# One block of every scanned chunk summed over its states on the vector engine, with the PSUM banks dealt out anew

### What is the reference?

```python
dA = jnp.exp(jnp.einsum('bld,dn->bldn', dt, A))
dBu = jnp.einsum('bld,bln->bldn', dt * u, Bm)

def step(hc, inp):
    dA_t, dBu_t, C_t = inp
    hc = dA_t * hc + dBu_t
    y_t = jnp.einsum('bdn,bn->bd', hc, C_t)
    return (hc, y_t)
...
y = jnp.transpose(ys, (1, 0, 2)) + u * D
y = y * jax.nn.silu(z)
out = jnp.einsum('bld,dm->blm', y, W_out)
```

### Which lines change?

The fourth block of each chunk (`b` = 3) no longer goes through `evacuate` and `add_back`. Its sum over the states is kept in SBUF (`y_last`), untransposed: it starts as `u*D` (`start_last` on PE, `y_start` on ACT), DVE adds `C * p_ht` once per state (`sum_last`), and PE transposes the whole once per chunk (`turn_last`). `p_y` so needs three banks, and `p_ht` gets two, used by blocks in turn; the gate is cut in two. Seven kinds of small operations on 128x4 elements (`shift_of`, `front_var`, `front_scale`) go from DVE to POOL, `add_skip` cuts its columns at bank borders, and many pieces of the other stages move by a step or a few.

```diff
-        p_y = ps("p_y", [P, KJ, CT])
+        p_y = ps("p_y", [P, KJ * SB * P])
         p_da = ps("p_da", [P, 2, CT])
-        p_ht = ps("p_ht", [P, DI])
+        p_ht = ps("p_ht", [P, 2, DI])
         p_m = ps("p_m", [P, CT])
...
+            def shift_of(mean, r, ready, part, part_done, dst, done, c):
+
+                wait(eng, s[ready], c, lambda i: i + 1)
+                eng.tensor_tensor(part, mean, r, ALU.mult).then_inc(s[part_done], 1)
+                wait(eng, s[part_done], c, lambda i: i + 1)
+                eng.tensor_tensor(dst, part, minus[:, :], ALU.mult).then_inc(s[done], 1)
...
                 wait(eng, s["fwd_done"], c, lambda i: NS * CB * i + CB * n + b + 1)
-                wait(eng, s["ret_done"], c, lambda i: NS * CB * i + CB * (n - 1) + b + 1)
-                eng.activation(hs[:, b, :], p_ht[:, :], ACT.Copy, scale=c_t[:, par, b, n:n + 1]).then_inc(s["evac_done"], 1)
+                wait(eng, s["ret_done"], c, lambda i: NS * SB * i + SB * (n - 1) + b + 1)
+                eng.activation(hs[:, b, :], p_ht[:, b % 2, :], ACT.Copy, scale=c_t[:, par, b, n:n + 1]).then_inc(s["evac_done"], 1)
...
+            def y_start(c, par):
+                wait(eng, s["y_first"], c, lambda i: i + 1)
+                wait(eng, s["y3_mm"], c, lambda i: i - 1)
+                eng.activation(y_last[:, par, :], p_m[:, :], ACT.Copy).then_inc(s["y_copied"], 1)
...
-                        if n == 0:
+                        if b < SB and n == 0:
                             if run["back"]:
                                 evacuate(back, 1 - par, NS - 1, b)
-                        elif run["main"]:
+                        elif b < SB and run["main"]:
                             evacuate(main, par, n - 1, b)
...
-            def gate(c, par, j):
...
+            def sum_last(c, par, n):
+
+                wait(eng, s["fwd_done"], c, lambda i: NS * CB * i + CB * (n + 1))
+                if n == 0:
+                    wait(eng, s["y_copied"], c, lambda i: i + 1)
+                else:
+                    wait(eng, s["stt_done"], c, lambda i: NS * i + n)
+                eng.scalar_tensor_tensor(out=y_last[:, par, :], in0=p_ht[:, (CB - 1) % 2, :], scalar=c_t[:, par, CB - 1, n:n + 1],
+                                         in1=y_last[:, par, :], op0=ALU.mult, op1=ALU.add).then_inc(s["stt_done"], 1)
+
+            def gate_first(c, par):
+                wait(eng, s["ret_done"], c, lambda i: NS * SB * (i + 1))
+                wait(eng, s["sz_done"], c, lambda i: i + 1)
+                wait(eng, s["o_mm"], c, lambda i: 2 * i)
+                eng.tensor_tensor(yg[:, :, 0:SB * P], p_y[:, :].rearrange("p (j t) -> p j t", j=KJ), sz[:, par, :, 0:SB * P],
+                                  ALU.mult).then_inc(s["gate_a"], 1)
+
+            def gate_last(c, par):
+                wait(eng, s["y3_mm"], c, lambda i: i + 1)
+                eng.tensor_tensor(yg[:, :, SB * P:CT], p_m[:, :].rearrange("p (j t) -> p j t", j=KJ), sz[:, par, :, SB * P:CT],
+                                  ALU.mult).then_inc(s["gate_b"], 1)
...
                         if run["main"]:
                             scan(main, n, j)
+                        if j == 0:
+                            if n <= 1:
+                                if run["back"]:
+                                    sum_last(back, 1 - par, NS - 2 + n)
+                            elif run["main"]:
+                                sum_last(main, par, n - 2)
...
                 if b == 0:
                     wait(eng, s["scan_done"], c, lambda i: NS * KJ * i + KJ * (n + 1))
-                wait(eng, s["evac_done"], c, lambda i: NS * CB * i + CB * n + b)
+                if b == 1:
+                    wait(eng, s["stt_done"], c, lambda i: NS * i + n)
+                else:
+                    wait(eng, s["evac_done"], c, lambda i: NS * SB * i + SB * n + max(b - 1, 0))
                 for j in range(KJ):
-                    mm = eng.transpose(p_ht[:, j * P:(j + 1) * P], h[:, n % 2, j, b * P:(b + 1) * P], ident[:, :])
+                    mm = eng.transpose(p_ht[:, b % 2, j * P:(j + 1) * P], h[:, n % 2, j, b * P:(b + 1) * P], ident[:, :])
                 mm.then_inc(s["fwd_done"], 1)
...
+            def start_last(c):
+
+                wait(eng, s["u_done"], c, lambda i: i + 1)
+                wait(eng, s["z_copied"], c, lambda i: KJ * (i + 1))
+                for j in range(KJ):
+                    mm = eng.matmul(p_m[:, j * P:(j + 1) * P], u[:, j, SB * P:CT], skip_diag[:, j, :], start=True, stop=True)
+                mm.then_inc(s["y_first"], 1)
+
+            def turn_last(c, par, after):
+                wait(eng, s["stt_done"], c, lambda i: NS * (i + 1))
+                if after:
+                    wait(eng, s["u_copied"], after, lambda i: KJ * (i + 1))
+                else:
+                    wait(eng, s["lg_done"], c, lambda i: i)
+                    wait(eng, s["y_copied"], c, lambda i: i + 1)
+                for j in range(KJ):
+                    mm = eng.transpose(p_m[:, j * P:(j + 1) * P], y_last[:, par, j * P:(j + 1) * P], ident[:, :])
+                mm.then_inc(s["y3_mm"], 1)
...
-            def convolve(c, j, k):
+            def convolve(c, j, k, back):
                 if k == 0:
                     wait(eng, s["u_copied"], c, lambda i: KJ * (i + 1))
+                    if j == 0 and back:
+                        wait(eng, s["gate_b"], back, lambda i: i + 1)
```

More of the change, by code:

```diff
@@ L24 @@
 CB = 4
+SB = CB - 1
 CT = CB * P
@@ L86, in sandwich @@
         gu_d = nc.dram_tensor("gu_d", (E * P, 2 * KD * 2 * FF), F32, kind="Internal").ap()
+        carriers = {n: sem(n) for n in ("sp_carrier", "pe_carrier", "dve_carrier", "pool_carrier")}
         ident = sb("ident", [P, P])
         logits = sb("logits", [P, NB, E])
-        mamba(nc, ctx, t, scan_b, x1_d, xn_d, logits, ident)
+        mamba(nc, ctx, carriers, t, scan_b, x1_d, xn_d, logits, ident)
         units = sb("units", [P, 2, NU], I32)
@@ L150, in mamba @@
         h_last = sb("h_last", [P, NS, KJ])
-        hs = sb("hs", [P, CB, DI])
+        hs = sb("hs", [P, SB, DI])
+        y_last = sb("y_last", [P, 2, DI])
+        minus = sb("minus", [P, CB])
         xb = sb("xb", [P, CB, DM])
@@ L372, in body @@
                             first_norm(back, (9, 10, 11, 13).index(g))
-                        if run["front"] and g == 27:
+                        if run["front"] and g == 29:
                             keep_halo(front)
+                        if run["pre"] and g == 34:
+                            front_var(at)
+                        if run["pre"] and g == 40:
+                            front_scale(at)
                         if run["pre"] and g in (45, 46, 47, 49):
@@ L377, in body @@
                         if run["back"] and g in (41, 42, 43):
+                            if g == 41:
+                                shift_of(m_mv[:, :, 0], m_r[:, :], "m_rs", m_mr[:, :], "m_mrs", m_nb[:, :], "m_nbs", back)
                             x1_norm(back, g - 41)
@@ L382, in body @@
                         if run["back"] and g in (53, 54):
+                            if g == 53:
+                                shift_of(n_mv[:, :, 0], n_r[:, :], "n_rs", n_mr[:, :], "n_mrs", n_nb[:, :], "n_nbs", back)
                             xn_norm(back, 2 * (g - 53))
                             xn_norm(back, 2 * (g - 53) + 1)
-                        if run["front"] and g in (55, 57):
-                            dt_times_u(front, 1 - par, (g - 55) // 2)
+                        if run["front"] and g in (57, 59):
+                            dt_times_u(front, 1 - par, (g - 57) // 2)
             steps(eng, body)
@@ L455, in z_copy @@
                 if j == 0:
-                    wait(eng, s["gate_done"], c, lambda i: KJ * (i - 1))
+                    wait(eng, s["gate_b"], c, lambda i: i - 1)
                 eng.activation(sz[:, par, j, :], p_m[:, :], ACT.Copy).then_inc(s["z_copied"], 1)
@@ L514, in body @@
                                 u_copy(front, (g - 4) // 2)
-                            if g in (14, 18, 22, 26):
-                                conv_copy(front, (g - 14) // 4)
-                            if g == 38:
+                            if g in (15, 19, 23, 27):
+                                conv_copy(front, (g - 15) // 4)
+                            if g == 39:
                                 xd_copy(front)
-                            if g == 39:
+                            if g == 40:
                                 c_copy(front, 1 - par)
[L521 to L526, removed]
-                        if n == 0:
+                            if g in (41, 42, 43, 44):
+                                dt_split(front, 1 - par, g - 41)
+                            if g in (46, 48, 50, 52):
+                                z_copy(front, 1 - par, (g - 46) // 2)
+                            if g == 54:
+                                y_start(front, 1 - par)
```

(104 more changed lines are left out.)

134 lines of the change are left out of this document (54 added, 80 removed).

### What does the profiler show before the change?

How to read it: one execution, slowest core, us unless ns; L and a number is a source line. 1 busy time by engine, 2 the same in 40 slices (tenths; PEclk the granted TensorE clock), 3 DMA queues, 4 the chain that set the end, 5 groups by cost and what they waited for, 6 DMA issues and landing times. The chain is left out here.

```text
span 4488.7 us, 61670 instructions
## 1 busy us (share of the span) xinstructions
PE 3376.7 (75%) x18268; PEld 2586.6 (58%) x18269; DVE 2483.5 (55%) x2951; ACT 2353.9 (52%) x4073; POOL 2668.0 (59%) x1944
## 2 busy tenths in 40 slices
PE   5888788878878877888787442009999999999930
PEld 1556556555555655565555321008888888888830
DVE  1666666666666666666667651005555555555534
ACT  3776776767767767767776310004444444444410
POOL 1566656665666666667657466755666666666630
PEclk8998898888888988988898755559999999999965
DMA  1111111111111111111111298656666666666644
GB/s 49 34 38 43 48 38 43 43 42 42 37 43 43 43 39 48 39 43 43 43 34 43 86 321 240 194 193 177 171 184 175 171 174 184 174 171 175 180 93 150
DMA packets 249908, 463.76 MB, mean 103 GB/s; under 512 B 16712, under 2 KB 196048, under 8 KB 239456
## 3 DMA queue, kind: packets, MB, share of 16 engines
q1 hardware_dynamic: 162720, 356.57, 25.2%
q0 software_dynamic: 53184, 71.08, 9.5%
q10 hardware_dynamic: 33792, 33.56, 2.7%
HBM read 335.02 MB, written 126.12 MB: 103 GB/s over the span
## 5 line engine op out<-in xcount | busy, mean ns | idle before, releaser
L641 DVE TENSOR_TENSOR_SCAN h<-p_da,h_last,dbu 128x512 f32<-128x512 f32 x1024 | 1299.2, 1278 | 808.9 <-ACT p_da L405 721.9
L307 POOL TENSOR_TENSOR dbu<-w,b_rows 128x1024 f32<-128x1024 f32 x512 | 1206.5, 2358 | 342.2 <-DVE h L641 341.8
L729 PEld LDWEIGHTS p_ht<-ident,h 128*128 128x128 f32 x4096 | 529.9, 154 | 785.3 <-DVE h L641 328.4
L412 ACT ACTIVATE hs<-p_ht,c_t 128x512 f32<-128x512 f32 x1024 | 702.3, 686 | 517.2 <-PE p_ht L729 516.6
L729 PE MATMUL p_ht<-ident,h 128*128 128x128 f32 x4096 | 713.5, 302 | 321.8 <-DVE h L641 262.1
L405 ACT ACTIVATE p_da<-dt,a_neg 128x512 f32<-128x512 f32 x1024 | 703.2, 687 | 108.2 <-DVE h L641 88.7
L738 PE MATMUL p_y<-ident,hs 128*128 128x128 f32 x4096 | 683.2, 296 | 16.2 <-DVE yg L649 15.9
L1496 POOL DMA_INDIRECT y_d<-res,tokens x284 | 443.2, 1560 | 368.7 <-ACT res L1408 207.1
L738 PEld LDWEIGHTS p_y<-ident,hs 128*128 128x128 f32 x4096 | 544.2, 155 | 20.0 <-DVE yg L649 19.4
L1486 POOL TENSOR_TENSOR act_lo<-act,act_hi 128x512 fp32r<-128x512 f32 x284 | 404.4, 1528 | 131.7 <-ACT act_hi L1401 130.1
L1437 DVE TENSOR_SCALAR gate<-p_g,b_gu 128x512 f32<-128x512 f32 x284 | 211.8, 746 | 416.7 <-PE p_g L1328 416.2
(11 more groups left out here) (194 smaller groups left out, 4837.6 us busy)
## 6 DMA issues: line engine op xcount, KB each, us to landing
gu<-gu_d SPq DMA_DIRECT2D x71, 2048.0 KB, 8.6
b_rows<-scan_b SPq DMA_DIRECT2D x64, 1024.0 KB, 8.6
x_rows<-xs_d SPq DMA_DIRECT2D x71, 516.0 KB, 8.4
rows<-xn_d ACTq DMA_DIRECT2D x64, 512.0 KB, 4.1
gu_d<-gu_cut SPq DMA_DIRECT2D x8, 2048.0 KB, 7.5
x_in<-in_x SPq DMA_DIRECT2D x16, 512.0 KB, 9.7
xb<-in_x SPq DMA_DIRECT2D x16, 512.0 KB, 9.7
x_d<-x SPq DMA_DIRECT2D x16, 512.0 KB, 2.9
```

Source lines behind the costliest of these rows:

```text
L307: eng.tensor_tensor(dbu[:, jp], w[:, par, 2 * jp:2 * jp + 2, :], b_rows[:, n // NG % 2, n % NG, :].unsqueeze(1).to_broadcast([P, 2, CT]), ...
L412: eng.activation(hs[:, b, :], p_ht[:, :], ACT.Copy, scale=c_t[:, par, b, n:n + 1]).then_inc(s["evac_done"], 1)
L641: eng.tensor_tensor_scan(h[:, n % 2, j, :], p_da[:, j % 2, :], dbu[:, j // 2, j % 2, :], h_last[:, n, j:j + 1], ALU.mult, ALU.add).then_in ...
L729: mm = eng.transpose(p_ht[:, j * P:(j + 1) * P], h[:, n % 2, j, b * P:(b + 1) * P], ident[:, :])
```

### How long did it take before?

| | |
|---|---|
| device time, median of 3 (lowest to highest) | 4485.87 us (4485.13 to 4496.41) |
| time of the profiled execution | 4490.6 us |
| its span in the profile | 4488.7 us |
| busy in the span: PE, DVE, ACT, POOL | 75%, 55%, 52%, 59% |
| busy from 600 to 2400 us, in steady passes: scans of DVE | 955.3 us, 753 of them |

### Did it help?

Change in run time: -0.71%.

The kernel after takes 4457.45 us (median of 4, 4452.86 to 4460.9) against 4487.44 us for the kernel before, measured beside it: a ratio of 0.9929, 95% interval 0.9911 to 0.9947, or 30 us.

A forecast was written before the change was run, and what follows sets the result against it. The prediction took a loop over all engines, none full, to set the scan stage's pace. Its terms, -115 - 28 + 40, made about -100 us: 4385 us, 8 times in 10 between 4290 and 4485 us.

The forecast's parts named there:

- a loop over engines sets the pace: Scan stage: no engine is full; a loop over all of them sets the pace, 9.56 us per state in steady passes.
- The sum fits into this hole: DVE's new sum, 0.688 us, fits DVE's 0.82 us wait ahead of the next state's first scan: about nothing gained or lost.
- strongest way to the other side: Second block's transposes wait for DVE's sum behind the next state's first scan: 0.3 us in each of 256 states, 4575 us.
- The gain from two banks and from a shorter ACT: Per state, PE waits less for evacuations and ACT is 0.69 us shorter where it carries other stages: 0.45 us, 115 us in all.
- the extra round per chunk: Start, turn and second gate through PE, ACT and DVE cost about 2.5 us x 16 = 40 us.
- PE need not wait for the evacuation in the second half of a state: With two banks PE skips this wait in each state; counted within the 115 us gain, no size of its own.
- The moved small operation: An operation of 1.775 us, moved from DVE to POOL, gives back up to 28 us.

### Why was the prediction wrong?

The main cause of the measured outcome: PE's transposes of the second block share their PSUM bank with the fourth block, so they wait for DVE's sum of the state before, which DVE takes up only behind the next state's first scan. That wait, with what follows from it, cost about 78 us. With the two banks dealt out so that the fourth block has one to itself, and all of DVE's work left in place, the kernel took 4379.21 us instead of 4457.45. Against the kernel before, a change worth 105 us (ratio 0.9764) was measured as 30.

Point by point (a state is the four scans of one of the 16 `n`; the convolution states are those in which PE also works on the convolution):

- That a loop over engines sets the pace, none of them full: right. ACT lost 150 us of work over the span, and most of that came back as waiting: its evacuations waited 494.8 us for PE between 600 and 2400 us, 387.9 before.
- "The sum fits into this hole, so there I expect about nothing gained or lost": DVE's sum against DVE's idle time ahead of a state's first scan. This is the step that failed. For DVE's own time it nearly holds: those 0.82 us are gone, the sum takes 0.725 us, and with a bank to the fourth block alone, cutting the sum to one column, which takes 136 us from DVE, gave 18 us. But the sum also releases a bank, and the engine behind that bank was not counted. In a convolution state after the change, PE's second block started 0.33 us later than with the banks dealt out that way, and the state was 0.33 us longer (7.28 against 6.95 us), no shorter than the same state before the change (7.17).
- The prediction named this wait as its strongest way to the other side and priced it at 0.3 us in each of 256 states, 77 us. Leaving it out of the likeliest case was wrong. That the total came out (78 us measured) was luck: only three of the 16 states lost about 0.3 us. In chunks 3 to 12, against the kernel with a bank to the fourth block alone, states 7 and 15 were 1.9 us longer each and state 0 was 0.9, together 4.6 of 5.46 us per chunk. In state 15 of chunk 13 PE waited 2.99 us for the sum and then ran 6.25 us at a granted clock of 0.50; with a bank to the fourth block alone it waited 0.34 us, and the granted clock over the state was 0.97. No run separates the wait from the clock.
- The gain from two banks and from a shorter ACT, put at 115 us: measured 79 us, as the kernel with a bank to the fourth block alone against the kernel before with only the moves of small operations and of other stages' pieces (4458.3 us). The 79 us are net of DVE's sum and of the extra round per chunk. They need the rest of the change: with most of the fourth block's evacuation and return cut inside the kernel before, only 24 us were gained. Where in a pass the 79 us lie was read from the lengths of states (2 and 3 shorter by 1.6 and 1.0 us, the convolution states 4 and 5 by 0.2), not tested one by one.
- "PE need not wait for the evacuation in the second half of a state", the early start from two banks: the kernel with a bank to the fourth block alone gives up that start for the third block and is the fastest of those that keep all the work. Its own worth was not measured.
- The moved small operation, up to 28 us, against 40 us for the extra round per chunk: the small operations moved alone made the kernel 20 us slower, and with all other pieces at the new steps too it was 21 us faster. Which of the many moved pieces brings the 41 us between them stays open, and the extra round was not measured by itself.

So the sum of the prediction, -100 us, is close to what the same work gives without the shared bank (-105 us), by luck: its terms are off in both directions. The measured -30 us is what the wait left of it.

A second look, at the loop: the kernel runs its first six and last five passes unrolled and the rest in a loop. In chunks 1 to 3, unrolled, the mean chunk fell from 153.7 to 147.3 us, and in chunks 12 to 14, unrolled too, from 149.7 to 146.8; in chunks 4 to 11, in the loop, it stayed at 153.6 us. One part of this is that in the loop a convolution state's first scan starts 0.21 or 0.35 us after the scan before it, while unrolled it follows at once; why was not tested. Before, that scan waited longer for ACT in any case; after, the sum and PE's second block stand behind it, and a convolution state takes 7.28 or 7.42 us in the loop, pass by pass in turn, against 7.01 unrolled. With a bank to the fourth block alone it is 6.95 or 7.03 against 6.87, so there less of that time is on the chain. The three convolution states (4 to 6) give only about 1 us of the 6 us between a looped and an unrolled chunk after the change; the rest stays open.

### What carries over to other kernels?

When work moves to an engine with idle time, look at what its end releases as well as at the hole that it fills: here DVE had room for the sum, but the sum held a PSUM bank that PE wanted at once. When buffers are dealt out, see which of their readers comes late, and try giving that one a buffer to itself; dealing the two banks out by turns cost 78 of 105 us here. The price was not even over the pass: most of it lay in two states, whose first scan itself came late. And when a large amount of removed work moves the time little, see whether the engine that lost it now waits longer at its next instruction.

### What did the runs show of the hardware?

An operation of DVE on 128x4 elements can take 2.15 us. In the kernel before, the same kind of operation at the same line takes 0.136 us at two of its three places (the row of one tile's instructions: shortest, median and longest time in ns):

```profile
L600 DVE SCALAR_TENSOR_TENSOR f_keep<-f_mv,f_keep x16: 136/2148/2160, 17.6 to 2153.8; 128x4 f32<-128x4 f32 x16
L600 DVE SCALAR_TENSOR_TENSOR m_nb<-m_mv,m_r x16: 134/136/161, 330.6 to 2521.5; 128x4 f32<-128x4 f32 x16
```

The timeline of before shows what runs beside the slow one:

```profile
1543.51 2.37 POOL L307 TENSOR_TENSOR dbu<-w,b_rows 128x1024 f32<-128x1024 f32 x1
...
1543.73 2.16 DVE L600 SCALAR_TENSOR_TENSOR f_keep<-f_mv,f_keep 128x4 f32<-128x4 f32 x1
```

DVE's operation starts 0.22 us after POOL's and ends with it (1545.89 and 1545.88). It reads two tensors from SBUF. The new sum on DVE reads one from SBUF and one from PSUM, and its 192 instances from 600 to 2400 us all took 0.723 to 0.728 us, also where they ran inside an operation of POOL (timeline of after):

```profile
1490.54 2.37 POOL L333 TENSOR_TENSOR dbu<-w,b_rows 128x1024 f32<-128x1024 f32 x1
...
1491.61 0.72 DVE L676 SCALAR_TENSOR_TENSOR y_last<-p_ht,c_t,y_last 128x512 f32<-128x512 f32 x1
```

```profile
L676 DVE SCALAR_TENSOR_TENSOR y_last<-p_ht,c_t,y_last x192: 723/725/728, 601.1 to 2398.9; 128x512 f32<-128x512 f32 x192
```

The Trainium skill's page "SBUF — State Buffer", section "Who interferes with whom", says that a DVE instruction with two SBUF inputs contends with a GpSimd instruction that reads SBUF. The section "Summary: rules for kernel authors" of that page of the Trainium skill says that the one issued second is fully blocked until the first finishes. The traces here agree, with 2.15 us against 0.136 for two inputs in SBUF and a constant 0.725 us for one.

So moving a piece by a step can cost or save some 2 us. With the small operations moved alone, the last DVE operation of the softplus (128x2048, two inputs in SBUF, untouched by that edit) took 4.32 us in eight of its 16 chunks, where it began 2.2 us after a POOL operation of 4.38 us; with all moves of the change it ran beside no POOL operation and took 2.29 us in all 16. How much of the 20 us that the small operations alone cost comes from this was not tested.
